# Three edge tiles of a chunk instead of two built from on-chip columns, with address lists of two-byte numbers

### Which function is being tuned?

```python
h = relu(layernorm(x))                                        # 12500 x 64
out = concatenate([h[src], edge_attr], axis=1)                # 400000 x 128
out = selu(out @ W1a + b1a) @ W1b + b1b
mean = segment_sum(out, dst) / max(segment_sum(1, dst), 1)
hh = concatenate([h, mean, u[0]], axis=1)
x = x + selu(hh @ W2a + b2a) @ W2b + b2b
```

### Which lines change?

A third tile, (3, 4), has no gather any more: 22 gathers a chunk in place of 23. Of the 384 edges of the three tiles, VectorE copies 160 columns (before 88), ScalarE 176 (before 120), SyncE fetches 48 rows as before. The address lists hold two-byte numbers in place of four-byte ones; one load still takes at most 24 of them, so a turn of 32 is 24 + 8 and one of 40 is 24 + 16. VectorE has two PSUM targets, one for each parity of the chunk, and no longer waits for `cols_ok` between `choose_halves` and its first turn. ScalarE's wait for the list and for `cols_ok` moves from ahead of the exp of q = 0 to ahead of its first turn. TensorE gets one more product with `W_dup` per chunk.

```diff
-LEFT_TILES = ((2, 4), (4, 4))
-LEFT = len(LEFT_TILES) * TILE
+LEFT_TILES = (((2, 4), (3, 4), (4, 4)), ((2, 4), (3, 4), (4, 4)))
 ROWS = 48
-ROWS_AT = LEFT - ROWS
-DVE_COLS = range(0, 88)
-ACT_COLS = range(88, ROWS_AT)
-DVE_TURNS = (20, 16, 16, 16, 20)
-ACT_TURNS = (24, 24, 24, 24, 24)
+COLS = [len(tiles) * TILE - ROWS for tiles in LEFT_TILES]
+COLS_MAX = max(COLS)
+LEFT = COLS_MAX + ROWS
+DVE_TURNS = ((32, 32, 32, 32, 32), (32, 32, 32, 32, 32))
+ACT_TURNS = ((32, 32, 32, 40, 40), (32, 32, 32, 40, 40))
...
-    pair_dram = nc.dram_tensor("pair_of", (CHUNKS, LEFT), I32, kind="Internal").ap()
+    pair_dram = nc.dram_tensor("pair_of", (CHUNKS, COLS_MAX), U16, kind="Internal").ap()
...
-        pair = [x_sb[0:1, spare + (2 + b) * LEFT:spare + (3 + b) * LEFT].bitcast(I32) for b in range(2)]
+        pair_at = spare + 2 * COLS_MAX
+        pair = [x_sb[0:1, pair_at + b * (COLS_MAX // 2):pair_at + (b + 1) * (COLS_MAX // 2)].bitcast(U16) for b in range(2)]
...
-        dve_ps = ps[:, 5, BANK - len(DVE_COLS):BANK]
-        act_ps = ps[:, 3, 0:len(ACT_COLS)]
+        dve_ps = [ps[:, 5, BANK - (b + 1) * DVE_MAX:BANK - b * DVE_MAX] for b in range(2)]
+        act_ps = [ps[:, 3, 0:ACT_MAX]] * 2
...
                     for t in range(GT):
-                        if (q, t) not in LEFT_TILES:
+                        if (q, t) not in LEFT_TILES[par]:
                             gather(G[:, s, t * D:(t + 1) * D], P_dram, par, q * GT + t, g_in[s])
...
-            def fill(par, q):
-                at = sum(ACT_TURNS[:q])
-                for e0, n in runs(ACT_COLS[at:at + ACT_TURNS[q]]):
+            def fill(c, par, q):
+                if q == 0:
+                    act.wait_ge(list_in[par], 48 if isinstance(c, int) else (turn[0] + (2 - par)) * 48)
+                    act.sem_inc(fill_step, 1)
+                    if not (isinstance(c, int) and c < RAW):
+                        act.wait_ge(cols_ok, c - 1)
+                        act.sem_inc(fill_step, 1)
+                at = sum(ACT_TURNS[par][:q])
+                for e0, n in runs(ACT_COLS[par][at:at + ACT_TURNS[par][q]]):
...
                 act.wait_ge(zg_ok, c * CG + (q + 1))
                 if not (first and q < 2):
                     act.wait_ge(s_ok, c * CG + (q - 1))
-                if fills and q == 0:
-                    act.wait_ge(list_in[1 - par], 48 if isinstance(c, int) else (turn[0] + (1 + par)) * 48)
-                    if not (isinstance(c, int) and c < RAW):
-                        act.wait_ge(cols_ok, c - 1)
                 nc.scalar.activation(E[:, slot, :], Z[:, slot, :], ACT.Exp, bias=ln_alpha[:, :])
...
                 nc.vector.tensor_tensor(Z[:, slot, :], rows, z_ps(slot), ALU.add).then_inc(zg_ok, 1)
                 if q == 0 and not (isinstance(c, int) and c < RAW):
                     choose_halves(c, par)
-                    if fills:
-                        dve.wait_ge(cols_ok, c - 1)
-                        dve.sem_inc(cols_step, 1)
                 if fills:
                     fill(1 - par, q)
```

More of the change, by code:

```diff
@@ L30 @@
 I32 = mybir.dt.int32
+U16 = mybir.dt.uint16
 ACT = mybir.ActivationFunctionType
@@ L65 @@
 NODE_Y = 128
-LEFT_TILES = ((2, 4), (4, 4))
-LEFT = len(LEFT_TILES) * TILE
+LEFT_TILES = (((2, 4), (3, 4), (4, 4)), ((2, 4), (3, 4), (4, 4)))
 ROWS = 48
-ROWS_AT = LEFT - ROWS
-DVE_COLS = range(0, 88)
-ACT_COLS = range(88, ROWS_AT)
-DVE_TURNS = (20, 16, 16, 16, 20)
-ACT_TURNS = (24, 24, 24, 24, 24)
-assert sum(DVE_TURNS) == len(DVE_COLS) and sum(ACT_TURNS) == len(ACT_COLS)
+COLS = [len(tiles) * TILE - ROWS for tiles in LEFT_TILES]
[3 more added lines that the diff above has]
+ACT_TURNS = ((32, 32, 32, 40, 40), (32, 32, 32, 40, 40))
+DVE_COLS = [range(0, sum(turns)) for turns in DVE_TURNS]
+ACT_COLS = [range(sum(turns), n) for turns, n in zip(DVE_TURNS, COLS)]
+assert all(sum(turns) == len(which) for turns, which in zip(ACT_TURNS, ACT_COLS))
+DVE_MAX = max(map(len, DVE_COLS))
+ACT_MAX = max(map(len, ACT_COLS))
 ROUND = 8388608.0
@@ L78 @@
 M = NODES // CHUNKS
-GATHERS = [GT - sum(g == q for g, _ in LEFT_TILES) for q in range(CG)]
-LAST_GATHERS = GATHERS[CG - 1]
+GATHERS = [[GT - sum(g == q for g, _ in tiles) for q in range(CG)] for tiles in LEFT_TILES]
+LAST_GATHERS = [of_group[CG - 1] for of_group in GATHERS]
 assert M * CHUNKS == NODES and M <= 128
@@ L86, in build @@
     row_dram = nc.dram_tensor("row_of", (CHUNKS, ROWS), I32, kind="Internal").ap()
-    pair_dram = nc.dram_tensor("pair_of", (CHUNKS, LEFT), I32, kind="Internal").ap()
-    half_dram = nc.dram_tensor("half_of", (2, CHUNKS, LEFT), F32, kind="Internal").ap()
+    pair_dram = nc.dram_tensor("pair_of", (CHUNKS, COLS_MAX), U16, kind="Internal").ap()
+    half_dram = nc.dram_tensor("half_of", (2, CHUNKS, COLS_MAX), F32, kind="Internal").ap()
     h_dram = nc.dram_tensor("normed", (NODES, D), F32, kind="Internal").ap()
@@ L118, in build @@
         W_dup = sb("W_dup", [128, D])
-        cols = sb("cols", [128, 2, LEFT])
+        cols = sb("cols", [128, 2, max(map(len, LEFT_TILES)) * TILE])
         row = [sb(f"row{b}", [1, ROWS], I32) for b in range(2)]
@@ L159, in build @@
         spare = (TILES + GROUPS + 3) // 4 * 4
-        half = x_sb[:, spare:spare + 2 * LEFT].rearrange("p (b e) -> p b e", b=2)
-        pair = [x_sb[0:1, spare + (2 + b) * LEFT:spare + (3 + b) * LEFT].bitcast(I32) for b in range(2)]
+        half = x_sb[:, spare:spare + 2 * COLS_MAX].rearrange("p (b e) -> p b e", b=2)
+        pair_at = spare + 2 * COLS_MAX
+        pair = [x_sb[0:1, pair_at + b * (COLS_MAX // 2):pair_at + (b + 1) * (COLS_MAX // 2)].bitcast(U16) for b in range(2)]
+        assert COLS_MAX % 8 == 0 and pair_at + 2 * (COLS_MAX // 2) <= NT * D - 8 * CHUNKS - 8
         window_at = x_sb[0:1, NT * D - 8 * CHUNKS - 8:NT * D - 8].bitcast(I32)
[L163 to L168, removed]
+        scratch = hot[0:CHUNKS, :, :, :].rearrange("p q t w -> p (q t w)")
+        left = scratch[:, 0:LEFT].bitcast(I32)
+        even = scratch[:, 0:COLS_MAX]
+        row_of = scratch[:, LEFT:LEFT + ROWS].bitcast(I32)
+        pair_of = scratch[:, LEFT + ROWS:LEFT + ROWS + COLS_MAX // 2].bitcast(U16)
+        whole = Z[0:CHUNKS, :, :].rearrange("p b d -> p (b d)")[:, 0:COLS_MAX]
+        odd = E[0:CHUNKS, :, :].rearrange("p b d -> p (b d)")[:, 0:COLS_MAX]
         late_mask = x_sb[:, TILES:TILES + GROUPS]
@@ L242, in build @@
         cols_step = sem("cols_step")
+        fill_step = sem("fill_step")
         dve_filled = sem("dve_filled")
@@ L356, in load_lists @@
             def load_lists(c, par):
-                sp.dma_start(pair[par][:, 0:ROWS_AT], pair_dram[bass.ds(c, 1), 0:ROWS_AT]).then_inc(list_in[par], 16)
+                sp.dma_start(pair[par][:, 0:COLS[par]], pair_dram[bass.ds(c, 1), 0:COLS[par]]).then_inc(list_in[par], 16)
                 for j in range(2):
-                    sp.dma_start(half[j * D:(j + 1) * D, par, 0:ROWS_AT],
-                                 half_dram[j, bass.ds(c, 1), 0:ROWS_AT].broadcast_to((D, ROWS_AT))
+                    sp.dma_start(half[j * D:(j + 1) * D, par, 0:COLS[par]],
+                                 half_dram[j, bass.ds(c, 1), 0:COLS[par]].broadcast_to((D, COLS[par]))
                                  ).then_inc(list_in[par], 16)
@@ L366, in fetch_rows @@
             def fetch_rows(par):
-                s = par * CG + LEFT_TILES[-1][0]
-                t = LEFT_TILES[-1][1]
+                q, t = LEFT_TILES[par][-1]
+                s = par * CG + q
                 for r0, n in runs(range(ROWS)):
@@ L398, in _ @@
             sp.dma_start(row_dram, row_of).then_inc(left_out, 16)
-            sp.dma_start(pair_dram[:, 0:ROWS_AT], pair_of).then_inc(left_out, 16)
+            sp.dma_start(pair_dram, pair_of).then_inc(left_out, 16)
             sp.dma_start(half_dram[0], even).then_inc(left_out, 16)
@@ L425, in step @@
                 if waits:
-                    sp.wait_ge(zg_ok, c * CG + (LEFT_TILES[-1][0] + 1 - RING))
+                    sp.wait_ge(zg_ok, c * CG + (LEFT_TILES[par][-1][0] + 1 - RING))
                     sp.sem_inc(rows_step, 1)
@@ L430, in step @@
                     if waits:
-                        sp.wait_ge(g_in[(1 - par) * CG + CG - 1], n * (16 * LAST_GATHERS))
+                        sp.wait_ge(g_in[(1 - par) * CG + CG - 1], n * (16 * LAST_GATHERS[1 - par]))
                         sp.sem_inc(rows_step, 1)
@@ L446, in _ @@
             load_row_list(3, 1)
-            sp.wait_ge(blank_ok, 2 * len(LEFT_TILES) + 2)
+            sp.wait_ge(blank_ok, sum(map(len, LEFT_TILES)) + 2)
             step(2, 0, 0, 1, waits=False, next_idx=False)
-            sp.wait_ge(g_in[CG - 1], 16 * LAST_GATHERS)
+            sp.wait_ge(g_in[CG - 1], 16 * LAST_GATHERS[0])
             load_idx(4, 0)
@@ L616, in _ @@
             for par in range(2):
-                for q, t in LEFT_TILES:
+                for q, t in LEFT_TILES[par]:
```

(67 more changed lines are left out.)

### Where does the old version spend its time?

One profiled execution on the slowest core, in us unless ns is written; L12 is line 12 of the kernel. 1 busy time (PEld: TensorE's weight loads), 2 busy tenths in 40 slices (PEclk: granted clock), 3 DMA queues, 4 the chain that ended last, 5 costly groups with the idle time before them and its releaser, 6 DMA issues.

```text
span 3645.1 us, 89270 instructions
## 1 busy us (share of the span) xinstructions
PE 2414.8 (66%) x14225; PEld 2337.7 (64%) x14225; DVE 1766.9 (48%) x14540; ACT 2107.7 (58%) x16618; POOL 2717.4 (75%) x2887
## 2 busy tenths in 40 slices
PE   5876666666666666666666766666666666766666
PEld 4876666666666666666666666666666666666665
DVE  6554544444544444444444544445444444444443
ACT  5665655555655555555555655555555555655554
POOL 6577777777777777777777777777777777777775
PEclk9555555555555555555555555555555555555555
DMA  7333323233323333322333323333333332333331
GB/s 177 65 63 70 61 60 60 60 70 61 61 60 60 61 70 61 60 60 60 66 63 64 61 61 61 61 70 62 61 61 61 71 62 61 61 61 64 66 64 34
DMA packets 197752, 236.65 MB, mean 65 GB/s; under 512 B 125011, under 2 KB 141378, under 8 KB 189445
## 3 DMA queue, kind: packets, MB, share of 16 engines
q1 hardware_dynamic: 91386, 136.38, 17.2%
q0 software_dynamic: 92128, 94.52, 14.0%
q10 hardware_dynamic: 14058, 4.23, 0.6%
HBM read 224.89 MB, written 9.98 MB: 64 GB/s over the span
## 4 chain that ended last, share of the span: by engine, by line
POOL 68%; issue 23%; DMA 2%; SPq 2%; DVE 1%; PE 1%; POOLq 1%; ACT 0%; DVEq 0%; ACTq 0%
POOL G L484 68%; DMA G<-message_table,idx 1%; SPq L375 1%; POOLq L506 1%; PE ps L1071 1%; DMA W_pair<-W1a 0%; DVEq L868 0%; SPq L370 0%; DMA message_table<-G 0%; POOLq L507 0%; DVE ps L873 0%; PE ps L1117 0%; DVE Z L912 0%; POOLq L515 0%; ACT sq L545 0%
## 5 line engine op out<-in xcount | busy, mean ns | idle before, releaser
L484 POOL DMA_INDIRECT G<-message_table,idx x2829 | 2669.1, 943 | 889.6 <-issue 856.9
L631 ACT COPY ps<-pairs 128x1 f32 x14760 | 1406.2, 152 | 783.1 <-issue 782.7
L1103 PE MATMUL ps<-hot,S 128*65 128x32 f32 x6250 | 794.7, 294 | 1165.4 <-DVE acc L891 1157.0
L1103 PEld LDWEIGHTS ps<-hot,S 128*65 128x65 f32 x6250 | 741.5, 228 | 1235.1 <-DVE S L921 1234.8
L1117 PE MATMUL ps<-W_edge,ea 65*128 65x64 f32 x6250 | 1450.2, 419 | 0.9 <-DVE flag L994 0.5
L1117 PEld LDWEIGHTS ps<-W_edge,ea 65*128 65x128 f32 x6250 | 1402.1, 332 | 1.2 <-DVE flag L994 0.6
L873 DVE TENSOR_REDUCE ps<-pairs 128x1 f32 x10824 | 720.7, 152 | 548.1 <-issue 545.3
L912 DVE TENSOR_TENSOR Z<-G,ps 128x320 f32<-128x320 f32 x615 | 298.8, 486 | 964.3 <-DMA G<-message_table,idx 933.4
L644 ACT ACTIVATE E<-Z,ln_alpha 128x320 f32<-128x320 f32 x625 | 350.8, 561 | 700.0 <-DVE Z L912 504.5
L921 DVE SCALAR_TENSOR_TENSOR S<-E,ps 128x320 f32<-128x320 f32 x625 | 298.5, 478 | 9.6 <-ACT ps L645 9.6
L901 DVE TENSOR_TENSOR hot<-ps,dstl 128x160 f32<-128x160 f32 x625 | 200.0, 320 | 193.3 <-issue 190.0
(11 more groups left out here) (109 smaller groups left out, 784.6 us busy)
## 6 DMA issues: line engine op xcount, KB each, us to landing
ea<-edge_t SPq DMA_DIRECT2D x125, 800.0 KB
G<-message_table SPq DMA_DIRECT2D x5904, 0.2 KB
G<-message_table,idx POOLq DMA_INDIRECT x2829
x_sb<-half_of SPq DMA_DIRECT2D x246, 52.0 KB
hx<-normed SPq DMA_DIRECT2D x125, 25.0 KB
hx<-x SPq DMA_DIRECT2D x125, 25.0 KB
out<-o_st ACTq DMA_DIRECT2D x125, 25.0 KB
idx<-src_t SPq DMA_DIRECT2D x125, 12.5 KB
```

The source lines that it names most:

```text
L484: pool.indirect_dma_start(dst_rows, None, table, bass.IndirectOffsetOnAxis(idx[par][:, tile:tile + 1], 0)).then_inc(signal, 16)
L631: last = nc.scalar.copy(act_ps[:, k:k + 1], pairs[:, held_at(value, PAIRS_AT, NODES // 2)])
L1103: last = mm(agg_ps, S[:, pq, t, :], hot[:, pq, t, :], start=(t == 0), stop=(t == GT - 1))
```

### What were the times without the change?

| | |
|---|---|
| median of 3 runs | 3644.88 us (3643.95 to 3651.49) |
| the profiled execution's own time | 3646.92 us |
| its span | 3645.1 us |
| GpSimd busy | 2717.4 us (75%) |
| TensorE busy | 2414.8 us (66%), granted clock 0.511 of full speed |
| ScalarE busy | 2107.7 us (58%) |
| VectorE busy | 1766.9 us (48%) |
| chain that ended last | GpSimd 68%, of it all the gathers L484; issue 23% |

### What was predicted before the run?

With one gather less, the loop through ScalarE and VectorE was to bound the kernel: 28.4 us summed, 28.1 us expected against 28.9 us a chunk, 0.8 us x 123, near 100 us off. Predicted 3545 us, range 3490 to 3900.

### Did it help?

Slower: a run takes 104.8% more time than it did.

| | before | after |
|---|---|---|
| median | 3644.61 us (3643.95 to 3651.49, 4 runs) | 7467.24 us (7461.63 to 7469.71, 4 runs) |
| ratio | | 2.048, 95% interval 2.044 to 2.051 |
| profiled execution, span | 3646.92 us, 3645.1 us | 7461.63 us, 7459.8 us |
| GpSimd busy | 2717.4 us (75%) | 2601.5 us (35%) |
| ScalarE busy | 2107.7 us (58%) | 2773.3 us (37%) |

What follows compares the result with a forecast made beforehand.

Steps and rivals of the forecast that it cites:

- the gathers set the pace before: GpSimd's gathers before the change: 28.9 us in each of 123 chunks, 1.26 us a gather, waits nearly all its own issue.
- one less is worth 155 us: GpSimd with 22 gathers: 27.7 us a chunk, 155 us less in all, 3490 us if nothing else takes over.
- a two-byte number loads in half the time: Address loads on ScalarE and VectorE: two-byte numbers assumed at half the four-byte time, some 65 ns each; no row showed it.
- its likeliest case: Loop through both engines with half-time loads: 28.4 us, 0.5 us under the old period; 28.1 us a chunk expected.
- Its way to the slow side: Address loads of two-byte numbers no faster than four-byte ones: near 4000 us; slower by over 0.2% given 0.41.
- the new limit is the loop through both engines: ScalarE's last turn after the node store, then `choose_halves`, VectorE's first turn and next chunk's steps: 28.4 us after.
- this loop at 23 us before: The loop through VectorE and ScalarE in the kernel before: 23 us by sum, hidden under the gathers' 28.9 us.
- the same loop takes about 35 us with four-byte numbers: Loop through both engines if two-byte numbers load no faster than four-byte ones: about 35 us with no overlap.
- 32 us with overlap of half the loads: The same loop in the slow case, half of the loads overlapped: some 32 us, ending near 4000 us.

### Why was the prediction wrong?

The prediction was 3545 us in a range of 3490 to 3900 us, with faster as the likelier side; measured were 7467.2 us. The main cause: loading an address of two bytes into a register costs about three times as much as one of four bytes. 24 of them take 5.02 us on ScalarE and 5.35 us on VectorE, against 1.50 and 1.60 us with four bytes, and the engine gets no new copies while its sequencer stands in the load. With the lists put back to four bytes and all else of the change kept, the kernel took 3828.0 us: the width alone is 3639 of the 3823 us lost.

- **That the gathers set the pace before, and that one less is worth 155 us: right.** With one gather less a chunk and none of the additional columns (the messages of 128 edges a chunk lack a part there) the kernel took 3492.1 us (3490 predicted). The gain was real; it lay under a new limit.
- **That a two-byte number loads in half the time: wrong, and the step on which the result hung.** The prediction said that no row shows this price and then built its likeliest case on half of the four-byte price. Its way to the slow side was "no faster", at about 4000 us, which already lay above the 3900 us where its range ended; dearer was not among the cases. At 209 to 228 ns a number, five loads of 24 and 8 on VectorE and ScalarE's last 24 and 16 add 30.7 us to a loop of about 29; 29.6 us were measured between the two widths. The kernel before with nothing but two-byte lists took 4864.2 us. Reading only the low half of four-byte numbers took as long (4870.4 us), so it is the width of the read, not packing or alignment.
- **That the new limit is the loop through both engines, with ScalarE's last turn behind the store: right.** The prediction put this loop at 23 us before, and the trace of before shows it bare: the first four chunks, in which VectorE waits 0.7 us in all for gathers and 14.4 us for ScalarE's last turns, took 23.4 to 23.8 us each. With four-byte lists VectorE waited for that turn in 93 of 123 chunks, 350.9 us in all. Putting the store behind the turn, with the same copies on both engines, brought 3828.0 down to 3608.4 us, 1.0% below the kernel before.
- **That the same loop takes about 35 us with four-byte numbers, 32 us with overlap of half the loads: too long.** Measured were 29.2 to 29.4 us for a chunk without VectorE's jump. The second figure does not follow from the prediction's own sums either: 28.4 us with loads at half price and 35 at full price make the full loads 13.2 us, and half of them hidden leaves 28.4 us again, near what was measured. The term that was mis-sized is the load under running copies: ScalarE's 24 + 16 copies ran 3.81 us without a gap, so the load of 16 (1.02 us) lay wholly under the copies before it; on VectorE the load of 8 mostly did, and of its load of 24 (1.60 us) 0.5 to 1.3 us showed as a wait. With two-byte numbers the second load no longer fits there: the same 16 copies came 2.3 us late.
- **Left out: VectorE's jump back to the head of its loop.** With four-byte lists the kernel was still 183 us slower than before. VectorE idled 8.8 us at the jump in the first half and made each second chunk 32.3 us, 3.1 us more than its neighbour, some 90 us over 29 jumps. Another 65 us or so are the 0.5 to 0.6 us by which all 123 chunks exceed the 28.7 of before; some 20 us come from the first four chunks, which before took 23.7 us each, and the rest from the start and the end. So also without the two-byte lists the change as it stood would have been slower, against the forecast: the third tile's columns cost 336 us and the gather brought 152.

### What carries over to other kernels?

When a change rests on the price of one operation in a form that no row shows, measure that form by itself, or give the case "several times dearer" a chance: here it was a load of two-byte numbers, and narrowing the data made each number three times the price. Count a register load as sequencer time that no busy share shows, look for it as "issue" and under the queue rows, and look for the step that puts one engine's wait into the other's loop before giving either more work; with four-byte lists, swapping a store and a turn of copies was worth 220 us, more than the gather that was taken away (152 us), and in the second half of the kernel it gave the pace back to the gathers.

### What did the runs show of the hardware?

- A register load costs by the number and by the width of each: four bytes 62 to 76 ns (8 in 0.605 us, 16 in 1.10 us, 24 in 1.50 us), two bytes 209 to 228 ns (8 in 1.71 to 1.82 us, 16 in 3.37 us, 24 in 5.02 to 5.35 us), much alike on ScalarE and VectorE, packed or four bytes apart. Why is not shown. The Trainium skill, "Runtime: NRT & Kernel Launch", section "Instruction fetch mechanics", gives about 200 ns a register for this instruction, even in bulk, and speaks of uncached loads; here the numbers lie in SBUF. The two-byte loads come near that; the four-byte loads are a third of it, and the measurement decides.
- A load can run while the copies queued before it still do. With four-byte lists ScalarE's load of 16 began at 2005.0 us, 1.2 us after its 24 copies had begun, took 1.02 us, and all 40 copies ran without a gap.
- At the jump back to the head of a loop an engine can idle for microseconds. VectorE's loop stands twice in its program with the same body, one copy for each half of the chunks. In the kernel before, VectorE idled 0.4 us at the jump in the first half and 3.0 to 6.7 us in the second; instruction fetches (8 KB each, on `q14`) numbered 6 between 200 and 1900 us and 143 between 2000 and 3700 us. With 160 columns a chunk in place of 88, and four-byte lists, it was 8.6 to 9.1 us in the first half and 3.3 to 3.5 us in the second, with 302 and 319 fetches in the same windows. With the columns of before, and all else of that kernel kept, it was at most 0.6 us in the first half. The Trainium skill, "Runtime: NRT & Kernel Launch", section "Instruction fetch mechanics", says that a taken branch to a target outside the window of instructions held makes the engine wait for a fetch; the trace agrees in kind. No run isolated it, and why the two halves differ stays open. The fetches of the page before and of the page after:

```profile
q14 instruction: 173, 1.41, 0.1%
```

```profile
q14 instruction: 681, 5.58, 0.3%
```
